# Covariance attention on one core: which engine makes the output blocks of the first fifteen images

## The edit

In the first fifteen images VectorE makes all four blocks of a tile, round by round (k = 0 and 1 in round 0, then in round 1), each with one scalar_tensor_tensor from PSUM. Before, it made three, in the order k0 r0, k0 r1, k1 r1, and the fourth (k1 r0) was copied by ScalarE to a buffer `shift` and added by GpSimd. The buffer is gone, and GpSimd only issues stores there. The last image keeps its split: VectorE makes k = 0, ScalarE and GpSimd k = 1.

```diff
-    DVE_BLOCKS, ACT_BLOCKS = 3, 1
+    DVE_BLOCKS = ROUNDS * KB
...
+    def dve_made(image, n, r, k):
+        if is_last(image):
+            return FREE + (IMAGES - 1) * TILES * DVE_BLOCKS + n * ROUNDS + r + 1
+        return FREE + count(image, TILES * DVE_BLOCKS, n * DVE_BLOCKS + r * KB + k + 1)
...
-            pool.memset(shift[:], 0.0).then_inc(shift_added, FREE)
...
             def store(image, n, k):
                 s = slot(image, n, k)
-                if k == 0:
-                    pool.wait_ge(out_added, FREE + dve_blocks(image, n) + ROUNDS)
-                else:
-                    pool.wait_ge(shift_added, FREE + act_blocks(image, n) + ACT_BLOCKS)
-                    pool.wait_ge(out_added, FREE + dve_blocks(image, n) + DVE_BLOCKS)
+                pool.wait_ge(out_added, dve_made(image, n, ROUNDS - 1, k))
                 pool.dma_start(out_blocks[number(image), :, k, bass.ts(n, TILE)], ring[:, s]).then_inc(stored[s], 16)
...
             for i in range(IMAGES - 1):
-                image = divmod(i, CYCLE)
                 for n in range(TILES):
-                    add_shift(image, n, 0)
                     for k in range(KB):
-                        store(image, n, k)
+                        store(divmod(i, CYCLE), n, k)
...
                 for k in range(KB):
 
-                    if k == 0 and r == 0 and (n == 0 or not is_last(image)):
-
-                        pe.wait_ge(out_added, FREE + dve_blocks(image, n) - 1)
+                    if not is_last(image):
+                        pe.wait_ge(out_added, dve_made(image, n, r, k) - KB)
+                    elif n == 0 and r == 0:
+                        pe.wait_ge(out_added, dve_made(image, n, r, 0) - KB + k)
                     elif k == 0:
-                        pe.wait_ge(out_added, FREE + dve_blocks(image, n) + r)
-                    elif r == 0 and (n == 0 or not is_last(image)):
-                        pe.wait_ge(out_added, FREE + dve_blocks(image, n))
+                        pe.wait_ge(out_added, dve_made(image, n, r, 0) - 1)
                     else:
-                        pe.wait_ge(wy_copied, FREE + act_blocks(image, n) + r)
+                        pe.wait_ge(wy_copied, act_made(n, r) - 1)
...
             def both_phases(image):
                 later = after(image)
                 for n in range(TILES):
-                    for r in act_rounds(image):
-                        copy_wy(image, n, r)
                     if n + 2 < TILES:
                         copy_y(image, n + 2)
...
             def add_out(image, n):
-                for k in range(KB):
-                    for r in range(ROUNDS):
-                        if k == 1 and r in act_rounds(image):
-                            continue
+                for r in range(ROUNDS):
+                    for k in range(1 if is_last(image) else KB):
```

More of the change, by code:

```diff
@@ L69, in is_last, with act_made @@
         return type(image[0]) is int and image == (CYCLES, 0)
-    def dve_blocks(image, n):
+    def dve_made(image, n, r, k):
         if is_last(image):
[L74 to L84, removed]
+            return FREE + (IMAGES - 1) * TILES * DVE_BLOCKS + n * ROUNDS + r + 1
+        return FREE + count(image, TILES * DVE_BLOCKS, n * DVE_BLOCKS + r * KB + k + 1)
+    def act_made(n, r):
+        return n * ROUNDS + r + 1
     def half_of(k, r):
@@ L130, in covariance_attention_kernel @@
         fold = sb("fold", [P, IC])
-        shift = sb("shift", [P, PAIR])
         moments = t_sb[:, 0:P + 1]
@@ L182, in spare, with shift_of @@
             return (IMAGES * UNITS + n) % SLOTS
-        def shift_of(image, n, r):
-            return ring[:, spare(n), bass.ts(r, PAIR)] if is_last(image) else shift[:]
+        def shift_of(n, r):
+            return ring[:, spare(n), bass.ts(r, PAIR)]
         block = ctx.enter_context(nc.Block())
@@ L205, in _ @@
                 for k in range(KB):
-                    made, blocks = (shift_added, act_blocks) if k else (out_added, dve_blocks)
-                    sp.wait_ge(made, FREE + blocks(LAST_IMAGE, n) + ROUNDS)
+                    if k == 0:
+                        sp.wait_ge(out_added, dve_made(LAST_IMAGE, n, ROUNDS - 1, k))
+                    else:
+                        sp.wait_ge(shift_added, act_made(n, ROUNDS - 1))
                     sp.dma_start(out_blocks[IMAGES - 1, :, k, bass.ts(n, TILE)], ring[:, slot(LAST_IMAGE, n, k)])\
@@ L220, in _, with add_shift @@
                                pattern=[[-1, P]], channel_multiplier=1).then_inc(ident_ready, 1)
-            pool.memset(shift[:], 0.0).then_inc(shift_added, FREE)
[L224 to L227, removed]
             def store(image, n, k):
                 s = slot(image, n, k)
-                if k == 0:
-                    pool.wait_ge(out_added, FREE + dve_blocks(image, n) + ROUNDS)
-                else:
-                    pool.wait_ge(shift_added, FREE + act_blocks(image, n) + ACT_BLOCKS)
-                    pool.wait_ge(out_added, FREE + dve_blocks(image, n) + DVE_BLOCKS)
+                pool.wait_ge(out_added, dve_made(image, n, ROUNDS - 1, k))
                 pool.dma_start(out_blocks[number(image), :, k, bass.ts(n, TILE)], ring[:, s]).then_inc(stored[s], 16)
+            def add_shift(n, r):
+                block_x = ring[:, slot(LAST_IMAGE, n, 1), bass.ts(half_of(1, r), PAIR)]
+                pool.wait_ge(wy_copied, act_made(n, r))
+                pool.tensor_tensor(block_x, block_x, shift_of(n, r), ALU.add).then_inc(shift_added, 1)
             for i in range(IMAGES - 1):
-                image = divmod(i, CYCLE)
                 for n in range(TILES):
-                    add_shift(image, n, 0)
                     for k in range(KB):
-                        store(image, n, k)
+                        store(divmod(i, CYCLE), n, k)
             for n in range(TILES):
                 for r in range(ROUNDS):
-                    add_shift(LAST_IMAGE, n, r)
+                    add_shift(n, r)
         @block.tensor
@@ L371, in copy_y, with copy_wy @@
                 act.activation(y_sb[:, n % 2, :], ps_y[:], ACT.Identity, bias=g_bias[:]).then_inc(y_ready, 1)
[L373 to L378, removed]
+            def copy_wy(n, r):
+                act.wait_ge(wy_done[1], rounds(LAST_IMAGE, n, r) + 1)
+                if r == 0:
                     act.wait_ge(stored[spare(n)], 16 * ((IMAGES * UNITS - 1 - spare(n)) // SLOTS + 1))
-                act.activation(shift_of(image, n, r), ps_out[:, 1, :, :], ACT.Identity,
-                               bias=w_bias[:, 1:2]).then_inc(wy_copied, 1)
+                act.activation(shift_of(n, r), ps_out[:, 1, :, :], ACT.Identity, bias=w_bias[:, 1:2]).then_inc(wy_copied, 1)
             def attention(image):
@@ L414, in _ @@
             act.wait_ge(weights_loaded, 2 * 16)
-            act.activation(y_sb[:, 0, 0:1], w_bias[:, 0:1], ACT.Copy).then_inc(wy_copied, FREE)
             for n in range(LAST):
@@ L424, in _ @@
                 for r in range(ROUNDS):
-                    copy_wy((CYCLES, 0), n, r)
+                    copy_wy(n, r)
                 if n + 2 < TILES:
```

## The computation

```python
B, C, H, W = (16, 256, 128, 128); IC = 32; m = h * w
g_x = jnp.einsum('ic,bcm->bim', g_w, xf) + g_b[None, :, None]
t = jnp.einsum('ic,bcm->bim', theta_w, xf) + theta_b[None, :, None]
mu = jnp.mean(t, axis=-1)
sigma = jnp.einsum('bim,bjm->bij', t, t) / m - mu[:, :, None] * mu[:, None, :]
attn = jax.nn.softmax(sigma / math.sqrt(ic), axis=-1)
y = jnp.einsum('bij,bjm->bim', attn, g_x)
w_y = jnp.einsum('ci,bim->bcm', w_w, y) + w_b[None, :, None]
return (w_y + xf).reshape(b, c, h, w)
```

## Where the time went without the edit

| | |
|---|---|
| time, median of 3 runs | 1293.4 us (1292.98 to 1293.84) |
| profiled execution | 1292.84 us |
| its span | 1290.9 us |
| PE, DVE, ACT, POOL busy | 80%, 44%, 27%, 35% |
| DMA | 538.22 MB, mean 417 GB/s |

### One profiled run, no edit

How to read it: one execution, slowest core, us unless ns; L and a number is a source line. 1 busy time by engine, 2 the same in 40 slices (tenths; PEclk the granted TensorE clock), 3 DMA queues, 4 the chain that set the end, 5 groups by cost and what they waited for, 6 DMA issues and landing times.

```text
span 1290.9 us, 18487 instructions
## 1 busy us (share of the span) xinstructions
PE 1026.8 (80%) x7392; PEld 343.9 (27%) x7392; DVE 573.5 (44%) x603; ACT 343.8 (27%) x458; POOL 454.0 (35%) x383
## 2 busy tenths in 40 slices
PE   5897978859798797788869769797786788869775
PEld 1323222212322223132222212222232222222211
DVE  1254545516455253453525425354352453626433
ACT  1232323213222232222313213232231222313233
POOL 0152534404344152342414315253241442415347
PEclk9899999979989798899999989999898899989988
DMA  9999999999999999999999999999999999999979
GB/s 391 422 399 426 425 426 426 425 425 426 425 426 427 427 422 426 407 424 426 425 427 423 426 402 415 426 426 425 420 425 426 385 420 426 426 427 417 427 300 380
DMA packets 73997, 538.22 MB, mean 417 GB/s; under 512 B 8224, under 2 KB 8384, under 8 KB 8384
## 3 DMA queue, kind: packets, MB, share of 16 engines
q1 hardware_dynamic: 39168, 285.23, 53.0%
q0 software_dynamic: 34560, 251.67, 46.5%
q10 hardware_dynamic: 192, 0.13, 0.0%
HBM read 268.57 MB, written 268.44 MB: 416 GB/s over the span
## 4 chain that ended last, share of the span: by engine, by line
DMA 46%; PE 31%; DVE 11%; issue 8%; ACT 3%; SPq 0%; POOLq 0%; POOL 0%; DVEq 0%; ACTq 0%
DMA out_dram<-ring 33%; DMA ring<-in_x_dram 13%; PE ps_out L302 13%; DVE ring L445 9%; PE ps_y L277 7%; PE ps_t L260 6%; PE ps_s L267 3%; ACT t_sb L366 2%; PE ps_s L315 1%; DVE tT L436 1%; PE ps_s L309 1%; ACT t_sb L388 1%; SPq L194 0%; ACT t_sb L386 0%; DVE t_sb L465 0%
## 5 line engine op out<-in xcount | busy, mean ns | idle before, releaser
L445 DVE SCALAR_TENSOR_TENSOR ring<-ps_out,weights_sb,ring 128x1024 f32<-128x1024 f32 x376 | 468.6, 1273 | 272.3 <-PE ps_out L302 271.1
L227 POOL TENSOR_TENSOR ring<-ring,shift 128x1024 f32<-128x1024 f32 x120 | 282.2, 2352 | 613.4 <-ACT shift L381 613.4
L302 PE MATMUL ps_out<-y_sb,v_sb 32*128 32x512 f32 x2048 | 351.7, 671 | 129.6 <-DVE ring L445 95.3
L260 PE MATMUL ps_t<-ring,weights_sb 128*32 128x512 f32 x2048 | 260.2, 617 | 75.1 <-DMA ring<-in_x_dram 67.4
L277 PE MATMUL ps_y<-ring,weights_sb 128*32 128x512 f32 x2048 | 286.8, 639 | 0.0
L436 DVE STREAM_TRANSPOSE tT<-t_sb 128x512 f32<-128x512 f32 x128 | 91.2, 713 | 387.9 <-ACT t_sb L366 360.6
L366 ACT ACTIVATE t_sb<-ps_t,weights_sb 128x512 f32<-128x512 f32 x128 | 88.0, 687 | 451.6 <-PE ps_t L260 451.6
L302 PEld LDWEIGHTS ps_out<-y_sb,v_sb 32*128 32x128 f32 x2048 | 102.5, 190 | 376.7 <-DVE ring L445 289.0
L236 POOL DMA_DIRECT2D out_dram<-ring x240 | 132.5, 552 | 186.7 <-DVE ring L445 178.1
L267 PE MATMUL ps_s<-tT 128*128 128x129 f32 x1024 | 156.2, 298 | 28.9 <-DVE tT L436 28.9
L267 PEld LDWEIGHTS ps_s<-tT 128*128 128x128 f32 x1024 | 131.0, 200 | 145.4 <-DVE tT L436 74.7
(11 more groups left out here) (25 smaller groups left out, 50.9 us busy)
## 6 DMA issues: line engine op xcount, KB each, us to landing
ring<-in_x_dram SPq DMA_DIRECT2D x256, 1024.0 KB, 10.6
out_dram<-ring POOLq DMA_DIRECT2D x240, 1024.0 KB, 30.3
out_dram<-ring SPq DMA_DIRECT2D x16, 1024.0 KB, 5.4
weights_sb<-in_weights_dram ACTq DMA_DIRECT2D x1, 98.0 KB, 5.2
w_sb<-in_w_wT_dram ACTq DMA_DIRECT2D x1, 32.0 KB, 5.6
```

Source lines behind the costliest of these rows:

```text
L227: pool.tensor_tensor(block_x, block_x, shift_of(image, n, r), ALU.add).then_inc(shift_added, 1)
L260: mm = pe.matmul(ps_t[q * IC:(q + 1) * IC, :], theta_sb[:, k, :], chunk(image, n, k, q), start=(k == 0), stop=(k == KB - 1))
L302: mm = pe.matmul(ps_out[:, k, c, :], v_sb[rows, bass.ts(k, P)], y_sb[rows, n % 2, :], start=True, stop=True)
L445: dve.scalar_tensor_tensor(out=block_x, in0=ps_out[:, k, :, :], scalar=w_bias[:, k:k + 1], in1=block_x, op0=ALU.add, op1=ALU.add).then_inc ...
```

## A guess before measuring

The prediction took the DMA engines, at about 426 GB/s, to bound the kernel; a quarter of about 9 us of DMA dips was to come back: 1293.4 - 2.3 = 1291.1 us, range 1286.5 to 1295.5.

## Timing with the edit

The kernel now needs 6.9% more time.

The changed kernel took 1378.3 us (median of 5 runs, 1375.7 to 1395.5) against 1293.0 us before: a ratio of 1.069, with a 95% interval of 1.066 to 1.071. That is 85 us slower. The profiled execution is the slowest of the five (1395.5 us, span 1393.6 us), so differences taken from its trace add up to some 100 us, not 85.

What follows compares the result with a forecast made beforehand.

Steps and rivals of the forecast that it cites:

- What the change takes off and what it adds lie mostly beside the DMA.: Whole span: GpSimd's additions (282.2 us) and ScalarE's copies (133.6 us) off, about 153 us of VectorE blocks added, mostly beside DMA.
- TensorE's alternation of two banks has cover, as its 1.14 us for a block is shorter than VectorE's.: TensorE's output rounds: 1.14 us a block against VectorE's 1.27 us, so alternating two banks was claimed to have cover.
- The first store gains some 0.2 us and the second 2.6.: An image's start: first store freed near 603.3 instead of 603.54 us, second near 604.6 instead of 607.20.
- A quarter of the 9 us of dips in the DMA was to come back, 2.3 us.: Image starts where stores run out: DMA windows below 426 GB/s sum to about 9 us; a quarter was expected back.
- The forecast's own rival: Each image's start: VectorE's fourth block delays transposes, or its chain meets the 4.76 us gap: about 1297 us; slower, chance 0.17.
- That the tail, the last image's output, is unchanged,: Last image: its code is unchanged, and with it the tail with its empty DMA at 1240 to 1246 us.

## Review

### Why the prediction was wrong

**Main cause, as measured.** The kernel became 85 us slower because both PSUM banks of a round were now emptied by VectorE, one block after the other, on a ring that closes once a tile (7.80 us before, 8.98 after), and because TensorE's granted clock was lower with it (0.91 in place of 0.95). Having ScalarE empty the second PSUM bank only after VectorE's first block, and nothing else changed from the kernel before, cost 69 us (1362.1 us, clock 0.92). Taking the transpose from ahead of the four blocks to between them, with all four still on VectorE, gave back 65 of the 85 (1312.8 us, clock 0.95), though a tile became only 0.28 us shorter. Filling TensorE's wait with unused matmuls in the tiles where it waits, with one more unused matmul beside the half that runs alone, gave back 45 (1333.0 us, clock 0.95), though no part of the ring became shorter. The three numbers overlap and are not to be added up.

**"What the change takes off and what it adds lie mostly beside the DMA."** This is the step that failed. It was judged by busy shares, 726 us or 56% of VectorE's span. VectorE's busy time came out as forecast (718 us) and did not matter. What mattered is that ScalarE had emptied one bank in parallel with VectorE emptying the other. In the changed kernel the wait for the second bank ends one block later, 1.2 us a tile, on a ring that goes from theta's matmuls over ScalarE's copy of t, VectorE's transpose and its first output block to TensorE's second round, the projection, the moments and theta again. The only slack was towards the DMA, and it was smaller than one tile makes it look: the ring took 7.80 us and the DMA 9.85 us for a tile's 4.19 MB at 426 GB/s, but a whole image, with its end where the stages run one after the other, took 72.3 us of computing against 78.8 us of DMA. The longer ring takes 5.9 us of these 6.5, which leaves nothing for a lower clock.

**"TensorE's alternation of two banks has cover, as its 1.14 us for a block is shorter than VectorE's."** The 1.14 us was read wrongly: in it TensorE makes both blocks of a round, eight instructions side by side on four row groups, and one block alone takes as long (1.13 us). Freed one VectorE block apart, the two take 2.32 us. The Trainium skill, "TensorE: Matmul & The Clock Gate", "Part 3: Packing small matmuls — row/col tiling", says that matmuls on different row groups run concurrently. This case's trace agrees: 1.14 us for eight together, 2.32 for four and four.

**"The first store gains some 0.2 us and the second 2.6."** Both came later instead, counted from the start of the copy of v that opens an image's output: the first after 7.17 us (658.29 to 665.46) against 5.89 before (597.65 to 603.54), the second after 10.57 (to 668.86) against 9.55 (to 607.20). In the changed kernel the first round of that image ran at a granted clock of 0.53, 2.19 us for its eight matmuls against 1.24.

**A quarter of the 9 us of dips in the DMA was to come back, 2.3 us.** The dips became wider: over the 20 us in which an image's first three tiles are made the DMA moved 238 GB/s, because computing had lost its lead over the DMA. DMA fell from 46% to 2% of the chain of waits.

**The clock was left out of the sum.** An image of the changed kernel with one unused matmul a tile took 78.1 us at a clock of 1.00, 82.1 at 0.94 and 85.2 at 0.90. At the full clock the longer ring would just have fitted under the DMA's 78.8 us. In the changed kernel the clock halves for some 3 us in most of the tiles that wait, right after TensorE waited 0.66 us or more for VectorE and then ran one half at a time: 10.55 us for a tile that takes 8.98 at the full clock. The Trainium skill, "TensorE: Matmul & The Clock Gate", "A second HAM failure mode: psum-queue depth-cycling", tells of a kernel whose short idles between groups of matmuls make the clock swing between its two levels. This case's trace agrees so far: the clock swings within a tile, no wait of TensorE in these tiles is longer than 1.7 us, and filling waits raised the clock from 0.91 to 0.95.

**The forecast's own rival** was the right mechanism in part: the fourth block delays the transposes and with them the moments. It priced this at a quarter of a microsecond for each of fifteen images, 1297 us, with a chance of 0.17 for all that is slower. The 85 us measured are more than twenty times that, since 1.18 us is paid in each of five tiles of an image, not a quarter once, and the clock comes on top.

**That the tail, the last image's output, is unchanged,** held nearly: from the start of the last copy of v to the end, 50.9 us before (1240.04 to 1290.9) and 52.7 after (1340.90 to 1393.6).

**What stays open.** With TensorE's waits filled and the clock at 0.95, 39 us were left. In the profiled executions 28 of 38 lie in the four images that begin a later pass of the loop, which have a gap of 3 to 5 us ahead of their first block (4.76 us in the chain of waits before) and also the lowest clocks of that run (0.90 to 0.92). Before, the DMA's backlog covered both; that the lost lead uncovers them is argued, not tested apart.

Why the clock falls is not settled either. In all, TensorE waited for VectorE's blocks no longer than before (89.2 us against 95.3), and the 7.80 us tiles of the kernel before, with a wait of 0.65 us, keep the full clock. But the clock of the kernel before can fall too where the wait is 1.65 us, as in these rows of it (the matmuls of a round 1, then a window):

```profile
405.23 1.81 PE L302 MATMUL ps_out<-y_sb,v_sb 32*128 32x512 f32 x8 [1.65 <-DVE ring L445]
...
407.00:409.00 2.00, 2.00 (x13) 1.77 (x11) 1.95 (x2) 0.00 (x0) 0.57 (x2) 0.50 1.00 422
```

That image had a mean clock of 0.90, in part behind a wait of 3.7 us for a load; that is as low as in the changed kernel, and it was hidden behind the DMA (81.78 us, 426 GB/s). So the low clock is not new with the change; it became more frequent (0.91 in place of 0.95 over the run), and computing was now the limit, so that it counted. The 45 us that the unused matmuls gave back are an estimate of the least that the clock cost; the rest of the 85 us is not split between ring and clock.

### What to carry to other kernels

Before moving work to an engine with idle time, look at what stands ahead of it in that engine's program and who waits for the result: if both are the same engine, the work is on a ring, and it sets the least time of each turn. Two PSUM banks emptied by two engines at once let the next matmuls run side by side; emptied by one engine they do not. Take the slack behind the DMA over a whole image, not over one tile: here it was 21% of a tile but 8% of an image. And write the computing down at both levels of TensorE's clock: 78.1 us an image fitted under the DMA at the full clock, and 85.2 at 0.90 did not.

### What the hardware showed that was not expected

- TensorE was 86% busy by the profile and was granted a mean clock of 0.90; the kernel that kept it 80% busy had 0.947. Waits of 0.66 to 1.65 us a tile, each followed by a round whose halves ran apart, went together with some 3 us at the half clock, and unused matmuls there made the kernel 45 us faster (1378.3 to 1333.0 us).
- A matmul on one of the two row groups that idled beside the running ones, by itself, neither raised the clock (0.909) nor changed the time beyond its spread (1380.9 us).
- The changed kernel's runs spread by 1.4% (1375.7 to 1395.5 us), those of the kernel before by 0.15%. Over its five runs the time followed the mean clock: 0.897 for 1395.5 us, 0.913 for 1375.7 us.
